# A four-layer block network: corners summed in PSUM, one-loop normalisation, last experts by slots

**Profile.** How to read it: one execution, slowest core, us unless ns; L and a number is a source line. 1 busy time by engine, 2 the same in 40 slices (tenths; PEclk the granted TensorE clock), 3 DMA queues, 4 the chain that set the end, 5 groups by cost and what they waited for, 6 DMA issues and landing times. The chain is left out here.

```text
span 12099.4 us, 75390 instructions
## 1 busy us (share of the span) xinstructions
PE 7054.2 (58%) x17502; PEld 3047.7 (25%) x17502; DVE 6804.5 (56%) x6952; ACT 3527.5 (29%) x6016; POOL 5507.9 (46%) x3419
## 2 busy tenths in 40 slices
PE   4333698511111000002978888878888787987998
PEld 1222333211110000001323333333333333333333
DVE  4665433388893111022378888888888886323443
ACT  2333332000000000001355545545544554212333
POOL 3444100000047677744078888888888885000000
PEclk6666699755555555556889989899898888997999
DMA  3444100420001122100023333333333332000000
GB/s 116 142 141 143 42 0 2 104 108 0 0 2 6 19 20 19 13 16 13 2 81 87 90 89 86 89 87 87 88 90 88 86 88 56 2 2 15 0 0 14
DMA packets 378845, 645.70 MB, mean 53 GB/s; under 512 B 83136, under 2 KB 152252, under 8 KB 377052
## 3 DMA queue, kind: packets, MB, share of 16 engines
q1 hardware_dynamic: 289084, 476.47, 13.5%
q0 software_dynamic: 89376, 165.16, 6.6%
HBM read 540.07 MB, written 100.81 MB: 53 GB/s over the span
## 5 line engine op out<-in xcount | busy, mean ns | idle before, releaser
L972 POOL TENSOR_TENSOR l2c_state<-l2c_dtx,l2c_b_all 128x1024 f32<-128x1024 f32 x1024 | 2388.0, 2356 | 546.2 <-PE banks L1039 451.1
L1039 PE MATMUL banks<-l2c_state,identity 128*128 128x512 f32 x4096 | 2169.7, 667 | 219.8 <-DVE l2c_state L1274 148.4
L1554 POOL DMA_INDIRECT gatg_rows<-gat_node_rows,gatg_idx x1152 | 1319.7, 1146 | 387.7 <-issue 387.7
L1308 DVE TENSOR_TENSOR_SCAN l2c_state<-banks,l2c_state 128x512 f32<-128x512 f32 x1024 | 1219.7, 1214 | 442.6 <-ACT banks L1206 390.7
L1206 ACT ACTIVATE banks<-l2c_dt,l2c_decay_rate 128x512 f32<-128x512 f32 x2048 | 1327.0, 684 | 241.7 <-DVE l2c_state L1308 236.8
L1308 DVE TENSOR_TENSOR_SCAN l2c_state<-banks,l2c_carry,l2c_state 128x512 f32<-128x512 f32 x1024 | 1251.6, 1266 | 59.1 <-ACT banks L1206 58.8
L1039 PEld LDWEIGHTS banks<-l2c_state,identity 128*128 128x128 f32 x4096 | 854.0, 214 | 1349.2 <-issue 1087.0
L1274 DVE TENSOR_TENSOR l2c_state<-l2c_state,banks 128x1024 f32<-128x1024 f32 x704 | 843.2, 1198 | 201.0 <-PE banks L1057 200.1
L1887 PE MATMUL banks<-identity,gat_runs 128*20 128x128 f32 x128 | 16.7, 301 | 1588.6 <-PEq L1756 1588.6
L356 POOL DMA_INDIRECT l0c_rows<-l0c_table,l0c_idx x576 | 547.1, 950 | 635.2 <-DVE l0c_sums L538 409.0
L981 POOL TENSOR_TENSOR l2c_state<-l2c_state,l2c_c_all 128x1024 f32<-128x1024 f32 x320 | 752.8, 2353 | 103.8 <-DVE l2c_carry L1265 103.8
(11 more groups left out here) (527 smaller groups left out, 10810.0 us busy)
## 6 DMA issues: line engine op xcount, KB each, us to landing
l2c_b_all<-l2c_rows SPq DMA_DIRECT2D x1024, 256.0 KB, 3.3
l2c_c_all<-l2c_rows SPq DMA_DIRECT2D x320, 256.0 KB, 4.4
gat_edge_rows<-gatg_rows SPq DMA_DIRECT2D x1, 49152.0 KB
gatg_rows<-gat_node_rows,gatg_idx POOLq DMA_INDIRECT x1152
l0c_table<-l0c_tok SPq DMA_DIRECT2D x256, 64.0 KB
gat_edge_rows<-gate_out SPq DMA_DIRECT2D x9, 1536.0 KB
l0c_rows<-l0c_table,l0c_idx POOLq DMA_INDIRECT x576
gat_dst_at_start<-gatg_rows SPq DMA_DIRECT2D x1, 8192.0 KB
```

Of the source, the lines that this page charges most:

```text
L972: pool.tensor_tensor(st[k % RING][:, :, :], dtx[c][:, :, :], both(b_all[k % B_SLOTS]), ALU.mult).then_inc(fed, 1)
L1039: last = pe.matmul(y_bank[h][:, :], K.ident[:, :], st[k % RING][:, h, :], start=(d == 0 and k % D_STATE == 0), stop=(k % D_STATE == D_STAT ...
L1308: dve.tensor_tensor_scan(st[k % RING][:, h, :], decay[k % 2][:, h, :], st[k % RING][:, h, :], initial, ALU.mult, ALU.add).then_inc(scanned, 1)
L1554: pool.indirect_dma_start(out=self.rows[j][:, f, :, :].rearrange("p a b -> p (a b)"), out_offset=None, in_=self.node_rows, in_offset=bass. ...
```

**Old kernel.**

| what | us |
|---|---|
| median of 3 runs | 12111.05 |
| lowest and highest | 12102.82, 12115.61 |
| profiled execution, its own time | 12101.55 |
| its span | 12099.4 |
| TensorE matmul busy | 7054.2 (58%) |
| VectorE busy | 6804.5 (56%) |
| GpSimd busy | 5507.9 (46%) |
| ScalarE busy | 3527.5 (29%) |

**Reference program.**

```python
def _ln_c(v, eps=1e-06):                      # _ln_t: the same over a token's channels, eps 1e-05
    m = jnp.mean(v, axis=1, keepdims=True)
    s = jnp.var(v, axis=1, keepdims=True)
    return (v - m) / jnp.sqrt(s + eps)

# deformable convolution, 9 taps, 4 corners a tap
out = gather(y0, x0) * ((1.0 - wy) * (1.0 - wx)) + gather(y0, x0 + 1.0) * ((1.0 - wy) * wx) + gather(y0 + 1.0, x0) * (wy * (1.0 - wx)) + gather(y0 + 1.0, x0 + 1.0) * (wy * wx)
...
y = sampled * mask
return jnp.einsum('bkhw,ok->bohw', y.reshape(b, C * KK, H, W), w_conv)

# last experts: E = 8, F = 512, C = ceil(1.25 * T / E) = 1280 slots an expert
idx = jnp.argmax(probs, axis=-1)
pos = (jnp.cumsum(one_hot, axis=0) * one_hot).sum(-1).astype(jnp.int32) - 1
kept = pos < C
buf = jnp.zeros((E, C, D), dtype=h.dtype).at[idx, pos_safe].set(x, mode='drop')
hmid = jax.nn.relu(jnp.einsum('ecd,edf->ecf', buf, w1) + b1[:, None, :])
ybuf = jnp.einsum('ecf,efd->ecd', hmid, w2) + b2[:, None, :]
y_tok = ybuf[idx, jnp.minimum(pos, C - 1)] * (prb * kept)[:, None]
y = jnp.nan_to_num(y, nan=0.0, posinf=10000.0, neginf=-10000.0)
```

**Modification.** The normalisation becomes one loop over pairs of 1024 columns: a matmul with a centring matrix puts the centred values in PSUM, ScalarE squares them, a second matmul spreads the variance over the partitions, ScalarE takes the logarithm and the exponential of minus half of it, and VectorE multiplies. In the deformable convolution ScalarE writes the first scaled corner of three taps to PSUM, and VectorE adds the other corners one by one with a multiply-add per tap and corner. The last expert stage sorts the tokens into 1280 slots an expert with a scatter to HBM, runs each expert on its own slots, and gathers the rows back.

```diff
+        centre, var = K.pair[0:2], K.pair[2:4]
...
+                with pe.Fori(0, TURNS) as i:
+                    for q in range(PAIRS):
+                        pe.wait_ge(normed, i * PAIRS + q + 1)
+                        for h in range(2):
+                            last = pe.matmul(centre[q][:, h * BLK:(h + 1) * BLK], K.centre[:, :], K.x[:, columns(i, q, h)], start=True, stop=True)
+                        last.then_inc(centred, 1)
+                    for q in range(PAIRS):
+                        pe.wait_ge(squared, i * PAIRS + q + 1)
+                        for h in range(2):
+                            last = pe.matmul(var[q][:, h * BLK:(h + 1) * BLK], K.mean[:, :], sq[q][:, h * BLK:(h + 1) * BLK], start=True, stop=True)
+                        last.then_inc(var_ready, 1)
             @block.scalar
+                act.preload_act_table_set("natural_log_exp_and_others")
+                act.wait_ge(eps_set, 1)
+                with act.Fori(0, TURNS) as i:
+                    for q in range(PAIRS):
+                        act.wait_ge(centred, i * PAIRS + q + 1)
+                        act.activation(sq[q][:, :], centre[q][:, :], ACT.Square).then_inc(squared, 1)
+                    for q in range(PAIRS):
+                        act.wait_ge(var_ready, i * PAIRS + q + 1)
+                        act.activation(root[q][:, :], var[q][:, :], ACT.Ln, bias=epsilon[:, 0:1]).then_inc(logged, 1)
+                    for q in range(PAIRS):
+                        act.wait_ge(logged, i * PAIRS + q + 1)
+                        act.activation(root[q][:, :], root[q][:, :], ACT.Exp, scale=-0.5).then_inc(inverted, 1)
             @block.vector
...
+                dve.sem_inc(normed, PAIRS)
+                dve.memset(epsilon[:, :], eps).then_inc(eps_set, 1)
+                    borders = K.pad[:, :].rearrange("p (b y x) -> p b y x", b=IMAGES, y=PADDED)
+                    for edge in (0, PADDED - 1):
+                        dve.memset(borders[:, :, edge, :], 0.0)
+                        dve.memset(borders[:, :, 1:PADDED - 1, edge], 0.0)
+                with dve.Fori(0, TURNS) as i:
+                    for q in range(PAIRS):
+                        dve.wait_ge(inverted, i * PAIRS + q + 1)
+                        dve.tensor_tensor(view(i, q), grid(centre[q][:, :]), grid(root[q][:, :]), ALU.mult).then_inc(normed, 1)
...
+                    for g in range(THIRDS):
+                        m = THIRDS * n + g
+                        pe.wait_ge(summed, m + 1)
+                        if m >= 2:
+                            pe.wait_ge(z_out, m - 1)
+                        for j in range(THIRDS):
+                            last = pe.transpose(z_bank[m % 2][:, j, :], sums[n % 2][:, THIRDS * g + j, :], K.ident[:, :])
+                        last.then_inc(turned, 1)
...
+                def first_corner(n, g):
+                    b, k, r = n // CHUNKS, n % CHUNKS, n % SLOTS
+                    if n:
+                        act.wait_ge(summed, THIRDS * (n - 1) + g + 1)
+                    for j in range(THIRDS):
+                        t = THIRDS * g + j
+                        last = act.mul(acc[g][:, j, :], rows[r][:, t, 0, :], weight[b % 2][:, k, t, 0:1])
+                    last.then_inc(scaled, 1)
...
+                    act.copy(zt[h % 2][:, THIRDS * g:THIRDS * (g + 1), at], z_bank[m % 2]).then_inc(z_out, 1)
...
+                    for g in range(THIRDS):
+                        first_corner(n, g)
+                        if n:
+                            turned_out(n - 1, g)
+                    if k < HALF and b + 1 < IMAGES:
+                        tokens(b + 1, k)
...
-                    low = rows[r][:, :, 2:4, :]
-                    dve.tensor_tensor(low, low, w_low[b % 2][:, k, :, :].unsqueeze(3).broadcast_to([P, TAPS, 2, P]), ALU.mult).then_inc(low_done, 1)
-                    dve.wait_ge(low_done, n + 1)
-                    dve.wait_ge(scaled, n + 1)
-                    if n >= 2:
-                        dve.wait_ge(turned, n - 1)
-                    dve.tensor_reduce(sums[n % 2][:, :, :], rows[r][:, :, :, :].rearrange("p t c d -> p t d c"), AX.X, ALU.add).then_inc(summed, 1)
+                    for g in range(THIRDS):
+                        m = THIRDS * n + g
+                        dve.wait_ge(scaled, m + 1)
+                        if n >= 2:
+                            dve.wait_ge(turned, m - 2 * THIRDS + 1)
+                        for c in range(1, CORNERS):
+                            for j in range(THIRDS):
+                                t = THIRDS * g + j
+                                if c > 1:
+                                    dve.wait_ge(corner_in, (m * (LAST - 1) + c - 2) * THIRDS + j + 1)
+                                to = acc[g][:, j, :] if c < LAST else sums[n % 2][:, t, :]
+                                last = dve.scalar_tensor_tensor(to, rows[r][:, t, c, :], weight[b % 2][:, k, t, c:c + 1], acc[g][:, j, :], ALU.mult, ALU.add)
+                                if c < LAST:
+                                    last.then_inc(corner_in, 1)
+                        last.then_inc(summed, 1)
...
+def capacity_moe(K, tag, E, F, names):
+
+
+    nc, a = K.nc, K.a
+    C = F // P
+    CAP = -(-5 * TOKENS // (4 * E))
...
+                    sp.dma_start(slots_in.rearrange("(p n r) d -> p n (r d)", p=P, n=GROUP),
+                                 blank[:, :].unsqueeze(1).broadcast_to([P, GROUP, E * CAP // GROUP])).then_inc(cleared, 16)
...
+                    for t in range(TILES):
+                        pool.indirect_dma_start(out=slots_in, out_offset=bass.IndirectOffsetOnAxis(ap=put_at[:, t:t + 1], axis=0),
+                                                in_=tok[:, t, :], in_offset=None, bounds_check=E * CAP - 1, oob_is_err=False).then_inc(placed, 16)
+                    pool.wait_ge(placed, 16 * TILES)
...
+                    for t in range(TILES):
+                        last = pe.matmul(logit_bank[:, t * E:(t + 1) * E], K.pad[:, t * P:(t + 1) * P], gw[:, :], start=True, stop=True)
+                    last.then_inc(logits, 1)
+                    for g in range(BLOCKS):
+                        if g >= 2:
+                            pe.wait_ge(tok_out, g - 1)
+                        for t in range(4):
+                            at = (4 * g + t) * P
+                            last = pe.transpose(tok_bank[g % 2][:, t * P:(t + 1) * P], K.pad[:, at:at + P], K.ident[:, :])
+                        last.then_inc(tok_turned, 1)
+                    pe.wait_ge(consts_in, 48)
+                    pe.wait_ge(hot_ready, 1)
+                    flat = hot[:, :, :].rearrange("p t e -> p (t e)")
+                    pe.matmul(rank_bank[:, 0:TILES * E], below[:, :], flat, start=True, stop=True)
+                    pe.matmul(total_bank[:, 0:TILES * E], ones[:, :], flat, start=True, stop=True).then_inc(ranked, 1)
...
+                        last = dve.tensor_tensor_scan(before[:, :, e], totals[:, :, e], none[:, :], 0.0, ALU.add, ALU.add)
+                    link(last)
+                    link(dve.tensor_tensor(v3(before), v3(before), totals, ALU.subtract))
+                    link(dve.tensor_tensor(v3(pos), v3(before), by_tile(rank_bank), ALU.add))
+                    link(dve.tensor_tensor(v3(pos), v3(pos), v3(hot), ALU.mult))
+                    link(dve.tensor_reduce(place[:, :], v3(pos), AX.X, ALU.add))
+                    dve.tensor_scalar(base[:, :], m[:, :], 64.0, float(CAP), ALU.add, ALU.mult)
+                    link(dve.tensor_scalar(over[:, :], place[:, :], float(CAP), float(SCAT_SKIP), ALU.is_ge, ALU.mult))
+                    link(dve.tensor_tensor(over[:, :], over[:, :], place[:, :], ALU.add))
+                    dve.tensor_tensor(put_at[:, :], over[:, :], base[:, :], ALU.add).then_inc(slots_known, 1)
...
+            SPANS = [(0, 4), (4, 4), (8, CAP // P - 8)]
...
+                    def turn_in(b):
+                        e, (at, n) = b // S, SPANS[b % S]
+                        if b % S == 0:
+                            pe.wait_ge(x_in[e % 2], 16 * (e // 2 + 1))
+                        if b:
+                            pe.wait_ge(t_out, b)
+                        for t in range(n):
+                            last = pe.transpose(t_bank[:, t * P:(t + 1) * P], xe[e % 2][:, at + t, :], K.ident[:, :])
+                        last.then_inc(t_made, 1)
+
+                    def first_layer(b):
+                        e, (at, n) = b // S, SPANS[b % S]
+                        pe.wait_ge(t_out, b + 1)
+                        for f in range(C):
+                            if b:
+                                pe.wait_ge(acted, C * (b - 1) + f + 1)
+                            pe.matmul(h_bank[f][:, 0:n * P], w1[:, e, f * P:(f + 1) * P], xT[b % 2][:, 0:n * P], start=True, stop=True).then_inc(h_made, 1)
+
+                    def second_layer(b):
+                        e, (at, n) = b // S, SPANS[b % S]
```

(138 more changed lines are left out.)

309 lines of the change are left out of this document (215 added, 94 removed).

**Outcome.** Run time went down by 9.0%.

The kernel after takes 11011.33 us (median of 8 runs, 11007.28 to 11018.93), against 12103.51 us before: a ratio of 0.9096, 95% interval 0.9087 to 0.9106. The profiled execution's span is 11002.1 us against 12099.4.

| stage | before, us | after, us | saved, us | predicted, us |
|---|---|---|---|---|
| last expert stage | 1172.6 | 419.0 | 754 | 690 |
| deformable convolution | 1240.3 | 1019.7 | 221 | 390 |
| eight normalisations | 545.2 | 425.2 | 120 | 75 |
| sum | | | 1095 | 1155 |

What follows compares the result with a forecast made beforehand. Savings of 690 us (last expert stage), 390 (deformable convolution, then paced by GpSimd's issuing) and 75 (normalisation) sum to 1155 us; forecast 10,960 us, between 10,800 and 11,140.

Steps and rivals of the forecast that it cites:

- last expert stage: Last stage of the kernel: slots instead of dense experts, 470 us instead of 1166, about 690 us saved.
- deformable convolution: Stage of 64 chunks: about 800 us after the change, with GpSimd setting the pace, about 390 us saved.
- eight normalisations: Normalisation, run eight times: 53 us each against 63, 75 us saved in all.
- two rows of 64 indirect transfers: Last expert stage: two runs of serial transfers, one issued every 1.25 us, 80 us a run.
- the experts: Last expert stage: 10,240 rows replace 65,536, about 220 us with matmuls, turns and filling.
- The layers' matmuls: Last expert stage: 160 matmuls of 512 columns at 1.03 us each, 165 us.
- The turns: Last expert stage: 160 turns beside the experts' 160 matmuls, estimated at 40 us.
- Routing: Last expert stage: routing around the expert work after the change, perhaps 65 us.
- the time before: Normalisation: each of the eight runs takes about 63 us before the change.
- ScalarE's scaling and VectorE's reduction: Deformable convolution before: 5.4 us and 8.0 us follow one another, at about 17 us a chunk.
- VectorE's products: Deformable convolution after: 27 products at some 0.29 us, 8 us a chunk, 9 us with the places.
- GpSimd's issuing: Deformable convolution after: sets the pace at 11.25 us a chunk, 720 us, about 800 with waits and tails.

**Why the prediction was right in its sum and wrong in one stage.**

The main cause of the gain is the last expert stage. Dense, it took 1172.6 us, 1061 of them expert work with TensorE busy for 1003; by slots it takes 419.0 us. With that stage alone put back to dense the kernel took 11773.8 us (one run) instead of 11011.3: some 760 of the 1092 us saved. The forecast of 10,960 us was 51 us too low, a sum in which a large miss in the deformable convolution (169 us) was covered in part by two smaller ones on the other side (64 and 45 us). That it came within 0.5% is partly luck.

**Last stage, predicted 690 us saved, measured 754.** The reasoning was that 10,240 rows replace 65,536, and that two rows of 64 indirect transfers at 1.25 us each stand around the experts. The scatter kept that pace (0.97 us busy, 0.30 between); the gather took 97.6 us instead of 80, as 21 of its 64 transfers held GpSimd for some 1.8 us. The term that was most off is the experts: 220 us were allowed, and they took 160 us, with TensorE busy throughout. The layers' matmuls took 147 us where 165 were reckoned: the 1.03 us a matmul had been read from a stretch of the dense stage that also held 67 us of matmuls for gate and bias and 58 us in which TensorE was idle. The turns took 26 us where 40 were allowed, and part of them ran beside the matmuls. Routing took 50 us where 65 were allowed. Two slips are small: the stage took 1172.6 us before, not 1166, and 1166 less 470 is 696, not 690.

**Normalisation, predicted 75 us saved, measured 120.** Afterwards one takes 50.2 to 56.0 us, as forecast (53). The term that was off is the time before: 63 us were read from one normalisation, but the mean of eight was 68 us, and the three that first clear the whole padded image (a memset of 7.8 us) took 73.5 to 74.7 us. Eight times 10 us is also 80 us, not 75.

**Deformable convolution, predicted 390 us saved, measured 221.** The stage works in 64 chunks of 128 positions, and the forecast for it had three steps, of which the last failed:

- Before, ScalarE's scaling and VectorE's reduction set the pace in turn, at about 17 us a chunk. Right, though the 5.4 and 8.0 us that it named make 13.4; in the trace of before one reduction starts 17.1 us after the last, with VectorE's product of the lower corners (2.5 us) and the hand-overs on top. The kernel before with its rows fetched by plain transfers that SyncE issues, GpSimd issuing nothing, still took 1120.8 of 1240.3 us in this stage, 17.5 us a chunk.
- After, VectorE's products take 8 to 9 us a chunk. Nearly right: a product takes 349 ns by the trace where 290 were reckoned, though without a wait they start 0.26 us apart, and with plain rows the kernel after needed 640.9 us, 10.0 us a chunk, everything included. The engines' chain became 480 us shorter, more than was forecast.
- GpSimd's issuing then runs beside the engines and sets the pace at 11.25 us a chunk, 720 us. This step failed. It took the slower of two engines as the pace, as if issuing cost the others nothing. Measured, the gathers add: 1019.7 us with them, 640.9 with plain transfers in their place, so 379 us, while GpSimd itself idled 435.6 us around them.

What the gathers do was shown by gathers that nothing reads: beside the plain transfers, 576 of them took the stage from 640.9 to 1313.3 us. VectorE ran 386 instructions in the 790 us in which GpSimd issued and 1526 in the 480 us after, with the DMA engines 0.33 busy in the first part. The engines started late. In the kernel after, a copy on ScalarE starts 23 us after the matmuls it waits for, in a stretch where only GpSimd and its gathers' transfers do anything, and the trace records TensorE's signal at 529.38 us for work that ended at 506.02. With gathers of a quarter of the bytes the stage was as long (1037.1 us), and with a third of VectorE's products 30 us shorter; with two row buffers instead of four, which held GpSimd's rows of gathers without a pause to 18 where they had reached 54, it was 68 us shorter (951.8 us).

The trace of before had a sign of it, if a weak one, ahead of the same copy:

```profile
L427 ACT COPY l0c_flat<-banks 27x512 f32<-27x512 f32 x16 | 9.2, 575 | 358.8 <-remote 191.7 <-PE banks L366 167.1
```

Of the 358.8 us that ScalarE idled there, 191.7 are put down to "remote", in seven waits: a signal came when no instruction that sends it had just ended. With plain rows in the kernel before no wait there was "remote", though 287.7 us of waiting for TensorE stayed. The prediction did not look at them. The Trainium skill, in "Perfetto Trace Analysis", section "Per-instruction lifecycle: what the profiler-reported window actually captures", says that waiting for a semaphore and the spreading of its update lie outside the profiled window; this case's trace agrees, since TensorE's record ends at 506.02 us and the idle time up to 529.40 us stands before ScalarE's next record, with no work in between to account for it.

So in the accounts of this stage the shorter engine chain is worth 480 us (1120.8 - 640.9, plain rows in both kernels), and 259 of them were given back because the gathers cost 379 us where they had cost 120. Why they cost more now was not tried apart. The new code hands work between the engines in thirds of a chunk where the old one handed over whole chunks, so more hand-overs can be late; that is argued, not shown. Nor do the runs show by what way the gathers delay the signals, by GpSimd's issuing or by the transfers. It isn't issuing without a pause alone: in the last stage 64 gathers are issued so, and the hand-overs beside them are prompt:

```profile
10926.48 0.94 POOL L1025 DMA_INDIRECT l3f_yt<-l3f_slots_out,l3f_back_at  x1 [0.30 <-issue]
10926.52 2.44 ACT L1033 ACTIVATE l3f_yt<-l3f_yt,l3f_gate 128x128 f32<-128x128 f32 x8 [10.08 <-DMA l3f_yt<-l3f_slots_out,l3f_back_at]
...
10929.24 0.91 DVE L1060 MEMSET l3f_clean<- 128x1024 f32 x1 [5.09 <-issue]
```

ScalarE ends at 10928.96 and VectorE goes on at 10929.24, 0.28 us later. What differs between the two stages stays open.

**What to carry to other kernels.**

When a dense stage is replaced by a sparse one, the rows that go and the serial transfers that come can be priced from the trace, and here that gave most of the gain. When transfers that GpSimd issues run beside a chain of engines that hand over often, don't take the slower of the two as the pace: look in the trace for engines that start long after the record of the work they wait for ended while GpSimd is in a row of issues, and price the stage once with plain transfers in their place. More buffers ahead are not always better: here four let GpSimd run up to 54 gathers in a row, and with two the stage was 68 us shorter.

**What the runs showed of the hardware.**

- 576 gathers whose data nothing reads made a stage 672 us longer (640.9 to 1313.3 us) with the DMA engines a third busy while they ran; one copy started 55 us after the work it waited for (540.6 to 595.3 us).
- With plain transfers that SyncE issues, of consecutive rows and the same size, the core moved 284 GB/s and the stage took 640.9 us; with GpSimd's gathers it was 172 GB/s and 1019.7 us. The Trainium skill, "DMA: Bandwidth & Descriptors", section "SWDGE vs HWDGE vs iDMA", says that GpSimd computes the descriptors of its transfers in software and that those of SyncE are made in hardware. The runs agree as far as they show it: GpSimd was busy 0.95 us for each gather and 0.00 us for SyncE's transfers.
- With 576 gathers that all read one row of memory beside plain transfers, the DMA engines were 0.94 busy at 86 GB/s, and ScalarE waited 788.9 us for the plain rows.
